# First cross attention of a gated two-layer block: a tile's weighting in two halves, with a place for max jobs between them

## The edit

A tile's weighting becomes two calls of two heads each. The first waits for the first exponential of the tile alone, the second for both; `weighed` is raised after the second. Between the halves is a further place for max jobs, so that a tile has four instead of three, and the count over which the jobs are spread goes from 3 to 4 times the tiles. The last tile's halves stand back to back, and so do those of any tile for which the count puts no job between them. The number of matmuls, of jobs and their order among themselves are as before.

```diff
-    LAST = 3 * (TILES - KT) - 9
+    LAST = 4 * (TILES - KT) - 12
...
-            def weigh(T0):
+            def weigh(T0, b):
 
                 u, t = divmod(T0, KT)
                 kn = key_tile(t)
-                if t == 0 and u >= 1:
+                if t == 0 and b == 0 and u >= 1:
                     pe.wait_ge(acc_free, u)
-                pe.wait_ge(probs_ready, 2 * T0 + 2)
-                for j in range(GH):
+                pe.wait_ge(probs_ready, 2 * T0 + b + 1)
+                for j in range(2 * b, 2 * b + 2):
                     ins = nc.tensor.matmul(acc[32 * j:32 * j + VW, :], V[0:kn, t, 4 * (u // 2) + j, :],
                                            probs[0:kn, T0 % 2, j, :],
                                            start=(t == 0), stop=(t == KT - 1), skip_group_check=True)
-                ins.then_inc(weighed, 1)
+                if b == 1:
+                    ins.then_inc(weighed, 1)
...
                 for b in range(2):
                     score(T0, b)
-                    done = max_jobs(done, 3 * T0 + b + 1)
-                if T0 >= 1:
-                    weigh(T0 - 1)
-                done = max_jobs(done, 3 * T0 + 3)
-            weigh(TILES - 1)
+                    done = max_jobs(done, 4 * T0 + b + 1)
+                for b in range(2):
+                    if T0 >= 1:
+                        weigh(T0 - 1, b)
+                    done = max_jobs(done, 4 * T0 + b + 3)
+            for b in range(2):
+                weigh(TILES - 1, b)
```

## The program it belongs to

```python
def _L0_xattn_ref(x, context, context_mask, Wq, Wk, Wv, Wo):
    DIM = 128
    HEADS = 16
    ...
    hd = DIM // HEADS
    scale = hd ** (-0.5)
    q = (x @ Wq).reshape(B, N, HEADS, hd).transpose(0, 2, 1, 3)
    k = (context @ Wk).reshape(B, M, HEADS, hd).transpose(0, 2, 1, 3)
    v = (context @ Wv).reshape(B, M, HEADS, hd).transpose(0, 2, 1, 3)
    scores = jnp.einsum('bhid,bhjd->bhij', q, k) * scale
    ...
    attn = jax.nn.softmax(scores, axis=-1)
    out = jnp.einsum('bhij,bhjd->bhid', attn, v)
    out = out.transpose(0, 2, 1, 3).reshape(B, N, DIM)
    return out @ Wo
```

## The kernel as it stood

| | |
|---|---|
| time, median of 3 | 2917.57 us |
| profiled execution: its own time | 2915.33 us |
| profiled execution: span | 2913.6 us |
| TensorE matmuls busy, whole span | 2514.0 us (86%) |
| VectorE busy, whole span | 2272.3 us (78%) |
| ScalarE busy, whole span | 1610.9 us (55%) |
| 1000 to 1050 us: PE, DVE, ACT busy | 44.76, 47.71, 38.91 us of 50 |
| 1000 to 1050 us: granted TensorE clock | 1.00 |

### Its profile

How to read it: one execution, slowest core, us unless ns; L and a number is a source line. 1 busy time by engine, 2 the same in 40 slices (tenths; PEclk the granted TensorE clock), 3 DMA queues, 4 the chain that set the end, 5 groups by cost and what they waited for, 6 DMA issues and landing times. The chain is left out here.

```text
span 2913.6 us, 38670 instructions
## 1 busy us (share of the span) xinstructions
PE 2514.0 (86%) x15228; PEld 885.7 (30%) x15228; DVE 2272.3 (78%) x2838; ACT 1610.9 (55%) x1776; POOL 106.7 (4%) x189
## 2 busy tenths in 40 slices
PE   5578889888889888598999999999999999947876
PEld 3111111111111111266334333333333343322234
DVE  4899999999989970342689899898989897557538
ACT  3867777777777779232544444444444444525622
POOL 3000000000000000000100000000000000020200
PEclk8579999999999999799999999999999999968878
DMA  7500000000000000110310000000000000010000
GB/s 171 115 2 1 1 1 1 1 1 1 1 1 1 1 1 1 52 51 7 124 52 1 1 23 28 5 1 27 24 5 23 28 1 8 1 45 28 2 10 8
DMA packets 38603, 62.25 MB, mean 21 GB/s; under 512 B 7735, under 2 KB 27682, under 8 KB 36920
## 3 DMA queue, kind: packets, MB, share of 16 engines
q1 hardware_dynamic: 34504, 44.75, 5.4%
q0 software_dynamic: 2816, 14.03, 1.7%
q10 hardware_dynamic: 1104, 1.00, 0.1%
HBM read 41.30 MB, written 18.38 MB: 20 GB/s over the span
## 5 line engine op out<-in xcount | busy, mean ns | idle before, releaser
L808 ACT ACTIVATE probs<-bank 128x1024 f32<-128x1024 f32 (+1 forms) x816 | 788.1, 1021 | 232.8 <-PE bank L674 231.7
L774 DVE TENSOR_REDUCE cmax<-bank 128x1 f32<-128x493 f32 (+1 forms) x973 | 843.6, 919 | 63.0 <-PE bank L662 39.1
L1754 ACT ACTIVATE probs<-scores,pen 128x1024 f32<-128x1024 f32 (+1 forms) x408 | 454.2, 1113 | 520.3 <-PE scores L1569 497.4
L1664 DVE TENSOR_REDUCE cmax<-maxps 128x2 f32<-128x986 f32 (+1 forms) x563 | 497.1, 905 | 43.8 <-PE maxps L1549 42.2
L1683 DVE TENSOR_TENSOR sums<-sums,probs 128x1024 f32<-128x1024 f32 (+1 forms) x400 | 485.2, 1213 | 54.0 <-ACT probs L1754 51.2
L662 PE MATMUL bank<-K,Q 50*128 50x493 bf16 x1456 | 384.0, 383 | 87.1 <-DVE cmax L774 75.6
L1584 PE MATMUL scores<-probs,Vs 128*64 128x512 f32 (+1 forms) x1632 | 447.7, 627 | 0.9 <-ACT probs L1754 0.8
L686 PE MATMUL bank<-probs,V 128*9 128x512 f32 (+1 forms) x3264 | 435.9, 606 | 6.6 <-ACT Oraw L787 6.0
L674 PE MATMUL bank<-Q,K 50*128 50x512 bf16 (+1 forms) x1632 | 358.1, 387 | 11.1 <-ACT probs L808 7.8
L662 PEld LDWEIGHTS bank<-K,Q 50*128 50x128 bf16 x1456 | 94.3, 93 | 572.3 <-DVE cmax L774 550.6
L1566 PE MATMUL scores<-qH,kH 64*128 64x512 f32 x816 | 236.1, 540 | 2.7 <-DMA shift<-negmT 2.7
(11 more groups left out here) (304 smaller groups left out, 2098.2 us busy)
## 6 DMA issues: line engine op xcount, KB each, us to landing
v_dram<-probs SPq DMA_DIRECT2D x12, 768.0 KB, 3.9
K<-k_parts_dram SPq DMA_DIRECT2D x36, 200.1 KB
Vs<-v_dram POOLq DMA_DIRECT2D x3, 1664.0 KB, 6.9
Vs<-v_dram POOLq DMA_DIRECT2D x3, 1600.0 KB, 6.7
e_w<-in_L_ffn_w SPq DMA_DIRECT2D x16, 256.0 KB, 5.9
ctx_sb<-in_ctx SPq DMA_DIRECT2D x1, 2400.0 KB
ctx_sb<-in_ctx SPq DMA_DIRECT2D x12, 192.0 KB, 5.7
k_parts_dram<-k_parts SPq DMA_DIRECT2D x6, 384.0 KB, 7.6
```

The costliest lines, as they stand in the source:

```text
L774: nc.vector.tensor_reduce(cmax[:, u % 2, n:n + w], mp[:, bank_of(k):bank_of(k) + w, 0:MW], AX.X, ALU.max).then_inc(maxed, 1)
L808: nc.scalar.activation(probs[0:kn, T0 % 2, 2 * b:2 * b + 2, :], sp2[0:kn, n % 2, :, :], ACT.Exp, scale=scale).then_inc(probs_ready, 1)
L1664: nc.vector.tensor_reduce(cmax[:, u % 2, n:n + w], mp[:, b:b + w, 0:MW], AX.X, ALU.max).then_inc(maxed, 1)
L1754: nc.scalar.activation(probs[0:kn, T0 % PROBS, :, :], sp2[0:kn, T0 % 2, :, :], ACT.Exp, bias=T["pen"][0:kn, 1, t:t + 1], scale=scale).then ...
```

## On the chip

Change in run time: +4.4%.

The changed kernel takes 3042.65 us (median of 4 runs, 3040.77 to 3052.0) against 2916.99 us before (median of 4 runs, 2915.61 to 2921.17): 1.0435 times as long (95% interval 1.041 to 1.0459), 125.7 us more. The profiled execution's span went from 2913.6 to 3039.0 us.

A forecast was written before the change was run, and what follows sets the result against it. TensorE would replace VectorE as the bound of the first cross attention: 2.7 us of work a tile against 2.55, plus 0.15 us of waits, 0.3 us x 350 tiles = 105 us more, hence 3020 us, between 2970 and 3095.

The forecast's parts named there:

- The direction and the size: Whole kernel, through the first cross attention: slower at chance 0.85, 3020 us; 0.10 faster, 0.05 within 0.2%.
- Two heads are no cheaper than four: Weighting on TensorE: two heads alone aren't cheaper; the second cross attention's two heads in four passes take 1.08 us.
- Which tiles pay: First cross attention: only tiles with a job between the halves pay, about 0.68 of them; the others stay as they are.
- The price of a restart: TensorE, second half of a weighting after a job: starts anew and costs another 0.98 us or so, 0.67 us a tile.
- VectorE's share before: First cross attention, 250 to 1000 us: VectorE sets the pace, its reductions taking 469.0 + 267.4 us of 750.
- TensorE becomes what bounds the stage: First cross attention after the change: TensorE has 2.7 us of work a tile, above the 2.55 us of before.
- The sum of slack and waits: First cross attention: at least 0.15 us x 350 tiles = 50 us; with 0.15 us of waits a tile, 105 us.
- Pooling the slack over all tiles: TensorE, first cross attention: 0.5 us of slack a tile set against 0.67 us of restarts a tile; all unabsorbed, 235 us.
- The way to the faster side: First cross attention: halves overlap with jobs between, VectorE loses half of its 34.7 us job waits; about 2900 us, faster 0.10.

## Looking back

### Why the prediction was right, and which term was mis-sized

The main cause of the slowdown: a max job, which needs all columns of the array, stands between two pairs of heads that otherwise run side by side in four groups of columns, so the second pair starts anew and takes as long as all four heads together. In 242 tiles this adds one more stretch of 0.97 us on TensorE, of which 0.52 us a tile show in the time (125.7 / 242). With the halves kept but no job between them the kernel took 2918.89 us against 2919.23; with the new count of places but every job behind the whole weighting, 2916.29 us against 2919.23; with the halves cut by queries instead of by heads, so that both use all four groups and a job still stands between, it took 2884.13 us against 2919.68. So neither the split with its second wait, nor the new count, nor the change between the forms of the matmuls explains the 126 us: only a job between pairs of heads costs.

- **The direction and the size.** Forecast were 3020 us, between 2970 and 3095; 3042.65 were measured, 125.7 us over before, all of it in the first cross attention.
- **Two heads are no cheaper than four: held.** It was read from another stage, where four passes of two heads took 1.08 us. In the changed kernel four passes take 1.03 us, and eight took 1.04 before. The Trainium skill, TensorE: Matmul & The Clock Gate, section Part 3: Packing small matmuls — row/col tiling, has matmuls on different 32-wide tiles of the array run at the same time and start in program order. By that rule a full-width matmul between two of them separates them, and the trace agrees: 0.97 us from the first half to the job, then 0.31, then the second half.
- **Which tiles pay: held.** The ones without a job between keep their eight passes in 1.05 us. A kernel with 323 such jobs instead of 242 took 3118.31 us, and one with 121 took 2983.93.
- **The price of a restart: short by 0.08 us.** The prediction took every step in front of a weighting as 0.22 us. It is 0.31, in the kernel before too, so a tile's work without a restart is 2.10 us (0.97 + 0.31 + 3.7 x 0.22) and not 2.0, and a restart adds 0.97 + 0.09 = 1.06 us of work, not 0.98. That the 0.09 us come from the change of form, from a job's matmuls to a weighting's, is an inference. The Trainium skill, TensorEngine Tiling (Array Packing), section Key Properties, says that a change of tiling mode drains TensorE; the 0.09 us agree with that, though no run here isolates them.
- **VectorE's share before: read too high, without effect.** The prediction added the two groups of reductions to 736.4 us of 750. Their records overlap, and VectorE was busy for 695.75 us. That VectorE set the pace held: TensorE waited 61.0 us for it. The sum of the forecast went by the 2.55 us a tile and didn't use the 736.4.
- **TensorE becomes what bounds the stage: held.** It waits 3.5 us in 750 for reductions instead of 61.0, and VectorE waits 114.5 us for it instead of 34.7.
- **The sum of slack and waits: the term that was off.** The prediction pooled TensorE's slack over all tiles (2.7 us of work against 2.55), which left 0.15 us a tile, and added 0.15 us of waits by estimate, 105 us in all. Measured is 2.91 us a tile in place of 2.55, 0.36 us more, and 0.36 x 350 is the 126 us. With the steps as measured the work is 2.10 + 0.68 x 1.06 = 2.82 us a tile, 0.27 over 2.55, which leaves 0.09 us of waits (an estimate from these figures). So the work was put too low by about 0.12 us and the waits, which had no row behind them, too high by 0.06: that the two partly cancel is luck.
- **Pooling the slack over all tiles: near enough here, wrong as a rule.** It gives nearly the right time here only because TensorE's average work is over 2.55 us. It fails below that: with a job between in every second tile the average work is 2.10 + 0.34 x 1.06 = 2.46 us, so pooling has no loss, yet a tile took 750 / 276 = 2.72 us and the kernel lost 64.3 us. There the split tiles took 3.26 us on average and the whole ones 2.45, against 2.56 before. So a split tile absorbs about a third of its 1.06 us itself, and the whole ones make good only 0.1 us each. That jobs are held back to later places isn't the cause: with all late jobs behind the whole weighting the kernel lost nothing (2916.29 us). At most two jobs are in flight ahead of VectorE, which has little spare time of its own, and that would explain why more isn't made good. This reading is argued from the waits on both sides in that trace; more banks for the jobs weren't tried. What is measured is the price: 0.53 us for each of the first 121 restarts, 0.51 for each of the next 121 ((125.7 - 64.3) / 121), and 0.91 for each of the last 81, near the full 1.06, when TensorE no longer waits for a reduction at all.
- **The way to the faster side: real, but not in this change.** Named was 2900 us, if the halves overlapped with the jobs and only the finer spread of jobs were left. With halves by queries and a job still between them the restart is cheap, since each half holds the array for 0.55 us in most tiles (1.10 for both, where a whole one holds it for 0.98), and the kernel came to 2884.13 us, 35.6 us below before (ratio 0.9878, 0.9862 to 0.9895). The stage is bound by VectorE, which then idles 36.7 us in 750 ahead of its reductions instead of 54.0. Its waits for jobs fell by 4.2 us in 750 (34.7 to 30.5) and not by half, so the named mechanism, VectorE waiting less for job matmuls, is only a part of the gain; where the rest comes from stays open.

### What to carry to other kernels

Matmuls that share the array by groups of columns are one unit of time: put a full-width matmul between them only where it separates complete sets, and cut such a unit along the streamed axis, not along the groups. Before an interruption is priced by average slack, ask whether the slack of one iteration can be used in the next; where buffers are two deep and the other engine is nearly full, price each interruption in its own iteration. Here that would have been 1.06 us less the 0.45 us of slack of one tile (2.55 - 2.10), 0.61 us by estimate against the 0.52 to 0.53 measured.

### What the hardware showed that was not expected

- A step in front of a weighting takes 0.31 us instead of 0.22, in the kernel before as well as after, where the array turns from 50-row matmuls over 128 columns to 128-row matmuls over 9.
- VectorE's reductions of the same form are as long as before (1178 and 662 ns against 1178 and 664), so the 35.6 us that the halves by queries gained didn't come from shorter ones. It got through 831 of them in 750 us instead of 801 by idling 36.7 us ahead of them instead of 54.0 and by a somewhat closer succession.
- Twice as many matmuls of half the length cost nothing where nothing stands between them: 16 passes over 256 columns show as 1.05 us in the timeline of the kernel with halves by queries, 8 passes over 512 as 1.04 before. The row with 16:

```profile
904.58 1.05 PE L689 MATMUL bank<-probs,V 128*9 128x256 f32 x16
```
